# Reordering the start of a fused local-attention and ternary feed-forward kernel: both query blocks first, feed-forward weight ahead of the key weight, whole-tile exponentials

## The edit

The order of work in the start changes on every engine, as does the form of the exponentials of windows 0 to 2. TensorE first runs 14 products of a zeroed tile, and four more after each of the first four transposes; then queries of blocks 0 and 1, then keys of blocks 0 and 1. The weight tiles are read in another order: query weight (after input tile 2), feed-forward weight, key weight (after feed-forward tile 4), value weight, output weight; the input tiles 4 to 10 wait for other tiles than before. VectorE sums the feed-forward weight before it touches any scores, and makes its first four tiles ternary before the mask of window 0. For windows 0 to 2, instead of 16 exponentials with a bias and an accumulated sum each, VectorE subtracts the maximum from the whole tile, ScalarE takes one exponential of it, and VectorE sums it by head.

```diff
@@ sync @@
-            e.wait_ge(s_wq[4], 16)
+            e.wait_ge(s_wq[2], 16)
             x_load(4)
             x_load(5)
-            e.wait_ge(s_wq[7], 16)
+            e.wait_ge(s_wq[4], 16)
             x_load(6)
             x_load(7)
-            e.dma_start(mk[:, :], mk_h[:, :]).then_inc(s_mk, 16)
-            e.wait_ge(s_wk[5], 16)
+            e.wait_ge(s_wq[7], 16)
             for k in range(8):
                 e.dma_start(wf32[k], w_h["wft"][128 * k:128 * k + 128, :].rearrange(
                     "p (a n) -> p a n", a=2, n=512)).then_inc(s_wf[k], 16)
-            e.wait_ge(s_wv[0], 16)
+            e.dma_start(mk[:, :], mk_h[:, :]).then_inc(s_mk, 16)
+            e.wait_ge(s_wv[1], 16)
             x_load(8)
@@ gpsimd @@
+            e.wait_ge(s_x[2], 16)
             for c in range(8):
-                if c < 2:
-                    e.wait_ge(s_x[2 * c], 16)
                 e.dma_start(w_b["wq"][:, H * c:H * c + H], w_h["wq"][128 * c:128 * c + 128, :]).then_inc(s_wq[c], 16)
+            e.wait_ge(s_wf[4], 16)
             for c in range(8):
                 e.dma_start(w_b["wk"][:, H * c:H * c + H], w_h["wk"][128 * c:128 * c + 128, :]).then_inc(s_wk[c], 16)
-            e.wait_ge(s_wf[5], 16)
...
-                if k == 6:
-                    key_rows(2)
+            key_rows(2)
@@ tensor @@
+            def warm(n):
+
+                for _ in range(n):
+                    e.matmul(p_p[:, 1024:1536], en[0][:, 0:128], en[0][:, 0:512], start=True, stop=True)
+
+            e.wait_ge(s_warm, 1)
+            warm(14)
             for i in range(4):
                 xn_by_pe(i)
+                warm(4)
             for c in range(8):
                 q_job(0, c)
+                if c in (5, 6, 7):
+                    xn_by_pe(c - 1)
+            xn_by_pe(7)
+            for c in range(8):
+                q_job(1, c)
             for c in range(8):
                 k_job(0, c)
-                if c in (2, 4, 6):
-                    xn_by_pe(c // 2 + 3)
-            xn_by_pe(7)
-            scores(0)
-            for c in range(8):
-                q_job(1, c)
-                if c == 1:
-                    scores(1)
-            for c in range(8):
-                k_job(1, c)
                 if c == 1:
                     e.wait_ge(s_wsum, 1)
                     e.matmul(p_a[:, 512:513], ones[:, :], wab[:, 8:9], start=True, stop=True).then_inc(s_wtot, 1)
-                if c == 2:
-                    scores(2)
-                if c == 3:
-                    e_by_pe(0)
-            e_by_pe(1)
+            scores(0)
+            for c in range(8):
+                k_job(1, c)
+                if c in (1, 5):
+                    scores(1 + c // 4)
+            e_by_pe(0)
             v_job(0, 0)
             v_job(0, 1)
+            e_by_pe(1)
@@ vector @@
+            def shift(w):
+                m = sm[w % 2][0:ROW, :].rearrange("p (h n) -> p h n", h=16, n=BK)
+                e.wait_ge(s_nmx, w + 1)
+                e.tensor_tensor(m, m, nmx[w % 2][0:ROW, :][:, :, None].broadcast_to([ROW, 16, BK]),
+                                ALU.add).then_inc(s_shift, 1)
+
             def weights(w):
 
                 e.wait_ge(s_exp, w + 1)
+                if w < WHOLE:
+                    e.tensor_reduce(den[w % 2][0:ROW, :], sm[w % 2][0:ROW, :].rearrange(
+                        "p (h n) -> p h n", h=16, n=BK), AX.X, ALU.add).then_inc(s_den, 1)
+                    e.wait_ge(s_den, w + 1)
...
-            mask_max(0)
-            wf_abs(0)
-            wf_abs(1)
-            mask_max(1)
-            for k in range(2, 6):
+            for k in range(8):
                 wf_abs(k)
-            weights(0)
-            wf_abs(6)
-            wf_abs(7)
...
-            signs(0)
+            for k in range(4):
+                signs(k)
+                ternary(k)
+            mask_max(0)
+            shift(0)
+            signs(4)
+            mask_max(1)
+            shift(1)
+            ternary(4)
+            weights(0)
+            signs(5)
+            weights(1)
+            ternary(5)
             mask_max(2)
-            ternary(0)
-            signs(1)
+            shift(2)
             e_copy(0)
...
             stats(8)
-            signs(3)
+            weights(2)
             normalise(8)
-            ternary(3)
+            e_copy(1)
             stats(9)
-            signs(4)
-            e_copy(1)
-            ternary(4)
             normalise(9)
@@ scalar @@
+            def exp_whole(w):
+                m = sm[w % 2][0:ROW, :]
+                e.wait_ge(s_shift, w + 1)
+                e.activation(m, m, AF.Exp).then_inc(s_exp, 1)
...
+            for c in range(8):
+                q_evict(1, c)
             for c in range(8):
                 k_evict(0, c)
...
+            for c in range(8):
+                k_evict(1, c)
+                if c in (2, 4, 7):
+                    exp_whole(c // 3)
             root(8)
-            exps(*parts[17])
-            root(9)
             v_evict(0, 0)
             v_evict(0, 1)
+            root(9)
```

More of the change, by code:

```diff
@@ L32 @@
 NEG = -1.0e30
+WHOLE = 3
 TQB = BW * TQ
@@ L186, in build_program @@
                                                  sem("rec"), sem("en"))
-        s_xv = sem("xv")
+        s_xv, s_warm, s_shift, s_den = sem("xv"), sem("warm"), sem("shift"), sem("den")
         s_te, s_et, s_av, s_att, s_o, s_out, s_xrb = (sem("te"), sem("et"), sem("av"), sem("att"), sem("o"),
@@ L205, in k_done @@
             return (s_ka, 8 * b + c + 1) if b < 2 else (s_ke, 8 * (b - 2) + c + 1)
-        order = [("q", n) for n in range(8)] + [("k", n) for n in range(8)] + [("q", n) for n in range(8, 16)]
+        order = [("q", n) for n in range(8)] + [("q", n) for n in range(8, 16)] + [("k", n) for n in range(8)]
         order += [("k", n) for n in range(8, 16)] + [("v", 0), ("v", 1)]
@@ L678, in _ @@
             e.memset(cst[:, 1:2], -0.5).then_inc(s_cst, 1)
+            e.memset(en[0][:, :], 0.0).then_inc(s_warm, 1)
             e.memset(ones[:, :], 1.0)
-            e.memset(en[0][:, :], 0.0)
             e.memset(en[1][:, :], 0.0)
@@ L713, in _ @@
             e.wait_ge(s_wthr, 1)
-            signs(0)
+            for k in range(4):
[11 more added lines that the diff above has]
+            ternary(5)
             mask_max(2)
-            ternary(0)
-            signs(1)
+            shift(2)
             e_copy(0)
[L719 to L722, removed]
             stats(8)
-            signs(3)
+            weights(2)
             normalise(8)
-            ternary(3)
+            e_copy(1)
             stats(9)
-            signs(4)
-            e_copy(1)
-            ternary(4)
             normalise(9)
-            signs(5)
-            weights(2)
-            ternary(5)
             for s in range(NW):
@@ L744, in _ @@
                     mask_max(s + 2)
+                    if s + 2 < WHOLE:
+                        shift(s + 2)
                 if s == 0:
@@ L819, in v_evict @@
                 e.copy(v_sb[w % 2][:, 512 * j:512 * j + 512], p_p[:, bank:bank + 512]).then_inc(s_ve, 1)
+            def exp_whole(w):
+                m = sm[w % 2][0:ROW, :]
+                e.wait_ge(s_shift, w + 1)
+                e.activation(m, m, AF.Exp).then_inc(s_exp, 1)
             def exps(w, of):
+                if w < WHOLE:
+                    if of[0] == 3:
+                        exp_whole(w)
+                    return
                 e.wait_ge(s_nmx, w + 1)
@@ L841, in _ @@
                 q_evict(0, c)
+                if 3 <= c <= 6:
+                    root(c + 1)
+                if c in (6, 7):
+                    xnt_copy(c - 2)
+            xnt_copy(6)
+            xnt_copy(7)
+            for c in range(8):
+                q_evict(1, c)
             for c in range(8):
                 k_evict(0, c)
[L844 to L856, removed]
+            for c in range(8):
+                k_evict(1, c)
+                if c in (2, 4, 7):
+                    exp_whole(c // 3)
             root(8)
-            exps(*parts[17])
-            root(9)
             v_evict(0, 0)
             v_evict(0, 1)
+            root(9)
             for s in range(NW):
```

## The computation

```python
xn = layernorm(x)                         # x: [2, 16384, 1024], float32
q = xn @ w_q + b_q; k = xn @ w_k + b_k; v = xn @ w_v + b_v      # 16 heads of 64
scores = q . k[window of 7] / 8           # only valid neighbours
attn = softmax(scores) @ v[window]
scale = max(mean(abs(weight)), 1e-5)
w_t = clip(round(weight / scale), -1, 1) * scale                # ternary
out = x + attn @ w_o + b_o + xn @ w_t.T
```

## Baseline

| | before |
|---|---|
| measured, median | 689.29 us |
| the profiled execution | 689.08 us, span 687.5 us on its slowest core |
| TensorE busy | 633.1 us, 92% |
| VectorE busy | 398.6 us, 58% |
| ScalarE busy | 338.6 us, 49% |
| GpSimd busy | 186.9 us, 27% |

### One profiled run, no edit

The page is one execution under the profiler, slowest core; times in us unless marked ns, Lnnn a source line. Parts: engine busy times, 40 slices in busy tenths (PEclk is TensorE's granted clock), DMA queues, the critical chain, the costliest instruction groups (busy, mean ns, idle before and its releaser), DMA issues.

```text
span 687.5 us, 15729 instructions; the slowest of 8 cores (681.6 to 687.5 us)
## 1 busy us (share of the span) xinstructions
PE 633.1 (92%) x5511; PEld 323.0 (47%) x5578; DVE 398.6 (58%) x525; ACT 338.6 (49%) x1420; POOL 186.9 (27%) x169
## 2 busy tenths in 40 slices
PE   1989757899999999899999999999999999999987
PEld 1444324454555554455455554555544455554443
DVE  6038995655556665656666555555666644445541
ACT  3357826455554445464554554545554544446530
POOL 3103765022212223202222222212312222222421
PEclk9999998999999999999999999999999999999999
DMA  7998965122222212022122222222111111112113
GB/s 164 179 206 233 199 131 154 32 92 93 92 93 92 76 67 108 31 78 75 71 88 93 93 94 93 88 67 93 63 43 51 49 64 67 66 66 95 63 62 122
DMA packets 20396, 65.11 MB, mean 95 GB/s; under 512 B 2400, under 2 KB 2528, under 8 KB 20320
## 3 DMA queue, kind: packets, MB, share of 16 engines
q1 hardware_dynamic: 11888, 39.47, 17.8%
q0 software_dynamic: 8432, 24.65, 14.0%
HBM read 55.72 MB, written 16.78 MB: 105 GB/s over the span
## 4 chain that ended last, share of the span: by engine, by line
PE 81%; DMA 5%; DVE 5%; issue 4%; ACT 2%; POOL 1%; SPq 0%; DVEq 0%; ACTq 0%; POOLq 0%
PE p_p L473 16%; PE p_p L483 16%; PE p_p L417 16%; PE p_p L395 14%; PE p_p L404 14%; DMA wk_b<-wk 4%; PE p_t L385 2%; PE p_t L378 2%; PE p_a L457 2%; ACT sm L827 1%; DMA x<-x 1%; PE p_s L438 1%; DVE wft_b L670 1%; DVE xr L654 1%; DVE neg L665 1%
## 5 line engine op out<-in xcount | busy, mean ns | idle before, releaser
L827 ACT ACTIVATE sm<-sm,nmx 122x64 f32<-122x64 f32 x576 | 192.6, 337 | 52.4 <-DVE nmx L601 52.2
L288 POOL TENSOR_TENSOR xr<-xr,brow 128x1024 f32<-128x1024 f32 x32 | 75.0, 2342 | 270.6 <-DMA xr<-x 270.6
L417 PE MATMUL p_p<-wv_b,xv 128*128 128x512 bf16 x540 | 126.0, 387 | 7.3 <-issue 5.9
L404 PE MATMUL p_p<-xnt,wk_b 128*128 128x470 bf16 (+1 forms) x576 | 123.5, 359 | 2.9 <-DMA wk_b<-wk 2.9
L395 PE MATMUL p_p<-xnt,wq_b 128*128 128x464 bf16 (+1 forms) x576 | 123.3, 362 | 2.1 <-ACT xnt L790 2.1
L473 PE MATMUL p_p<-wft_b,xnt 128*128 128x512 bf16 x511 | 120.7, 379 | 2.8 <-ACT v L819 1.9
L819 ACT CAST v<-p_p 128x512 bf16<-128x512 f32 x72 | 41.1, 574 | 163.9 <-PE p_p L417 163.7
L483 PE MATMUL p_p<-wo_b,att 128*128 128x512 bf16 x482 | 119.0, 379 | 2.5 <-DVE att L644 1.0
L827 ACT ACTIVATION_READ_ACCUMULATOR sm<-sm,nmx 122x1 f32 x576 | 109.1, 189 | 0.0
L654 DVE TENSOR_TENSOR xr<-p_p,xr 128x512 f32<-128x512 f32 x64 | 44.2, 691 | 92.2 <-PE p_p L483 89.3
L582 DVE TENSOR_SCALAR kt<-p_p,bias_sb 128x470 bf16<-128x470 f32 (+1 forms) x56 | 39.0, 697 | 97.4 <-PE p_p L404 97.4
(11 more groups left out here) (65 smaller groups left out, 463.2 us busy)
## 6 DMA issues: line engine op xcount, KB each, us to landing
xr<-x SPq DMA_DIRECT2D x32, 512.0 KB, 4.5
x<-x SPq DMA_DIRECT2D x31, 512.0 KB, 3.9
out<-xr POOLq DMA_DIRECT2D x31, 512.0 KB, 3.0
wq_b<-wq POOLq DMA_DIRECT2D x8, 256.0 KB, 9.6
wk_b<-wk POOLq DMA_DIRECT2D x8, 256.0 KB, 25.0
xnt<-wft SPq DMA_DIRECT2D x4, 512.0 KB, 8.6
wv_b<-wv POOLq DMA_DIRECT2D x4, 512.0 KB, 11.4
wo_b<-wo POOLq DMA_DIRECT2D x4, 512.0 KB, 26.2
```

Of the source, the lines that this page charges most:

```text
L288: e.tensor_tensor(xr[t % NR][:, :], xr[t % NR][:, :], brow[:, :], ALU.add).then_inc(s_xrb, 1)
L404: op = e.matmul(p_p[:, bank:bank + n_k(b)], w_b["wk"][:, c * H + 128 * k:c * H + 128 * k + 128], xcols(k, TQB * b, n_k(b)), start=(k == 0) ...
L417: op = e.matmul(p_p[:, bank:bank + 512], xv[w % 2][:, 3 * BK * k + BK * par:3 * BK * k + BK * par + 2 * BK], w_b["wv"][:, 4096 * par + 512 ...
L827: op = e.activation(m[0:ROW, BK * h:BK * h + BK], m[0:ROW, BK * h:BK * h + BK], AF.Exp, bias=nmx[w % 2][0:ROW, h:h + 1], accum_out=den[w % ...
```

## Expected

The steady part was taken as bound by TensorE, the later half of the first 125 us mostly by VectorE. Thresholds 18 to 19.5 us earlier against about 14.5 us more VectorE work: 689.3 - 5 = 684, predicted 684.3 us, range 679.5 to 688.5.

## Timing with the edit

Change in run time: +1.7%.

The changed kernel takes 700.61 us where the kernel before takes 689.2 us: a ratio of 1.0169, with a 95% interval of 1.0146 to 1.0191. It is 11.4 us slower; 684.3 us was forecast. Times are medians of all executions; an execution disturbed on one die (here one of four, 762.04 us) counts in them, but not in the ratios.

A forecast was written before the change was run, and what follows sets the result against it.

The forecast's parts named there:

- 18 to 19.5 us earlier: Start, VectorE: the feed-forward weight's thresholds were to be known some 18 to 19.5 us before the constant's 71.77 us.
- 3.5 to 5 us for the end of this stretch: VectorE, thresholds to the normalisation at 107.80 us: this stretch was to end 3.5 to 5 us earlier.
- VectorE sets the end of the start: First 125 us, later half: TensorE waits mostly for VectorE, directly or through ScalarE; second attention product waits 4.03 us.
- The size of the added work: VectorE behind the thresholds: moved mask-and-maximum pairs and weights plus six new operations, 4.9 + 2 + 7.5, about 14.5 us.
- thresholds at 52 to 54 us: Start: feed-forward weight read by 48 us, sum added on TensorE after both query blocks and two key jobs.
- The reads were put at 48 us: Start, weight reads: query weight and eight input tiles by 32 us, feed-forward weight by 48 us.
- 36 + 14.5: VectorE from thresholds to normalisation: 36 us of work without a gap before, plus about 14.5 us added.
- The zero products were priced: First queries on TensorE: a raised clock saves perhaps 2 us, mostly ending in the wait for input tiles 6 and 7.
- The warning about ScalarE: ScalarE in the start: evictions of the values stand behind the third whole-tile exponential, taking back some of the time freed.
- The other side: Start: key weight or feed-forward sum late, thresholds at 60 us, stretch end 110.5 us, kernel 692 us; slower had 0.09.

## Review

### Why the prediction was wrong

The forecast was 684.3 us, 5 us faster; the kernel takes 700.61 us, 11.4 us slower. The main cause is VectorE's work in the start. The changed kernel puts 14.7 us more of it between the thresholds of the feed-forward weight and the normalisation of the eleventh input tile (tile 10), and the thresholds come only 4.3 us earlier to pay for it, at 67.5 in place of 71.8 us. About 18 to 19.5 us earlier was forecast. (Of its own 3.5 to 5 us for the end of this stretch the forecast took the 5; that is small beside the miss.)

- **That VectorE sets the end of the start was right.** With six VectorE operations of about 1.25 us taken out of the changed kernel (the maximum not subtracted, the weights not divided by their sum) it took 693.41 us, 7.2 us less. With the whole-tile exponentials alone put into the kernel before, it took 696.92 us against 690.64, 6.9 us more by the ratio, with TensorE's order untouched. So the exponentials in three steps make some 7 of the 11.4 us.

- **The size of the added work was right, the gaps in it were missing.** About 14.5 us were forecast, 14.7 us measured. Time without work in the stretch also grew, from 1.5 to 4.4 us: 26 gaps in place of 10, nearly all of 0.1 to 0.2 us, and one of 0.95 us for ScalarE. Most of this isn't due to the six operations, as 3.75 us are left without them; what it is due to in the new order wasn't tried. So from the thresholds on, the stretch is 53.6 us long in place of 36.0.

- **The step that failed first was "thresholds at 52 to 54 us".** They came at 67.5 us. The sums over the feed-forward weight were complete at 53.9 us, early enough for 54 to 55 us. (The reads were put at 48 us; with tiles 4 to 7 read early VectorE waited for the last tile of this weight until 51.6 us.) But the product that adds them is in TensorE's order behind both query blocks, and the second queries began at 48.4 us, not at about 37, which 52 to 54 us implied (12.6 us of queries and two key jobs of 3.3 us stand between). They need input tiles 4 to 7. The chain of the changed kernel shows how these arrive:

```profile
12.60 8.08 DMA wq_b<-wq
20.75 10.05 DMA sm<-x
30.89 1.30 DVE bst L566 x2
...
34.25 1.29 DVE bst L566 x2
...
41.23 1.29 DVE bst L566 x2
```

  Tile 4 is read only once a query-weight tile has landed, takes 10.05 us beside the rest of that weight, and then each tile passes through statistics, root and normalisation before the next begins: 3.34 us a tile at best, 13.8 us from tile 4's landing to the end of the last normalisation. I had priced the landing and not this chain. In the kernel before it ran more slowly still (20.1 us, 32.60 to 52.72), but among key jobs of the first block, which didn't need it. With tiles 4 to 7 read and placed earlier the constant behind the thresholds was read 7.2 us earlier, and the kernel took 694.27 us.

- **The step that failed behind it, and weighs more: the stretch was taken as fixed work that slides with its start.** With tiles 4 to 7 read early and the product moved forward, the thresholds' constant was read at 53.4 us, as forecast, and the kernel took 696.05 us, still slower than before: that wins back 4.6 of the 16.3 us between forecast and result (5.0 by ratios). From the thresholds to the normalisation the forecast had 36 + 14.5, 50.5 us; in this kernel it was 62.3 us, of which VectorE worked 51.5 and stood 10.8, 6.55 of them waiting for the scores of window 0. These need the first keys, which now come behind both query blocks. In the changed kernel the first scores come at 77.58 us; in the kernel before they came here:

```profile
53.51 0.43 PE L438 MATMUL p_s<-kt,qt 64*58 64x64 bf16 x32
```

  In the kernel before VectorE did the masks of windows 0 and 1 and the first weights while the feed-forward weight was still landing. The time of four kernels goes with the start of window 0's mask: at 82.2 us (the changed kernel) it is 700.61, at 77.1 (product moved forward alone) 696.59, at 76.7 (both) 696.05, at 75.0 (early tiles alone) 694.27 us; the two in the middle can't be told apart. Of the 11.4 us, the six operations don't explain about 4 us (693.41 us without them, a ratio of 1.0056). They belong to the new order of work, of which no run separates the parts further.

- **The zero products were priced about right.** The first 48 query products took 9.60 us, and 12.10 us without them: 2.5 us where perhaps 2 were forecast. That this is the clock is read from durations: eight transposes before them took 0.61 us with zero products and 1.01 us without, as they do later at a granted clock of 1.00 and of 0.50, while the granted clock in the profile is 1.00 there in both kernels. Without them the kernel took 700.33 us against 700.61: the gain ended in waits for input tiles, first of all for tile 4, where I had named 6 and 7. No part of the loss is shown to be theirs.

- **The warning about ScalarE held, but it is small.** Its third whole-tile exponential waits 8.38 us for VectorE, and the evictions of the values stand behind it:

```profile
104.92 1.06 ACT L835 ACTIVATE sm<-sm 122x1024 f32<-122x1024 f32 x1 [8.38 <-DVE sm L612]
...
107.69 1.05 ACT L830 CAST v<-p_p 128x512 bf16<-128x512 f32 x2
```

  TensorE stands 2.51 us for them before the first attention product, at 109.10 us. VectorE has no wait of this length in the stretch; its longest is 0.95 us. What it costs the kernel was not tried alone.

- **The other side was named, with late thresholds, but from another cause.** If the reads of the key weight or the sums came late, thresholds at 60 us were to give 692 us. It was neither of them but TensorE's order. The kernel landed beyond that, with thresholds at 67.5 us and 3 us of gaps on top. By the same sum, 67.5 + 53.6 is 121.1 in place of 107.8: 13.2 us by the rows, of which 1.8 are given back later. I had given a slower kernel a chance of 0.09, because I put a bound on the reads and none on TensorE's queue.

The Trainium skill, page Perfetto Trace Analysis, section Optimizing Scalar/DVE Operations, says that grouping into larger operations can raise throughput if the engine is saturated. The traces agree as to ScalarE's own time: 16 exponentials of a window start some 0.33 us apart, 5.3 us, and the whole tile takes 1.05 us. But in the kernel before ScalarE was busy for 16.89 of the 36.03 us from the thresholds to the normalisation and wasn't the limit there, and the price, about 2.5 us a window, fell on VectorE, busy for 34.49 us of them.

### What to carry to other kernels

Moving work from one engine to another pays only if the one that receives it has room in that very stretch: look at the busy time of the window, not of the whole span. Before counting on data that arrives earlier, follow the one small instruction that releases its users, and read what stands ahead of it in its own engine's order. And a stretch that is full of work isn't a fixed block: work that filled the time of a transfer adds to the path when it is moved behind it, and it can bring waits of its own along.

### What the runs showed that I had not expected

Simple VectorE operations stretch beside GpSimd. In the changed kernel the comparison of a feed-forward tile with a threshold, at L680, takes 0.81 us alone, and 2.62 us at 78.09 us, beside this GpSimd operation:

```profile
77.49 2.66 POOL L317 TENSOR_TENSOR wft_b<-wft_b,neg 128x1024 bf16<-128x1024 bf16 x1
```

It ends at 80.71 us, 0.56 us after the GpSimd operation (80.15 us). The Trainium skill, page SBUF — State Buffer, section Who interferes with whom, calls the port pair that both share an exclusive lock: the one that comes second waits until the first is done. The trace agrees with a wait of this kind, as far as the rough times of GpSimd show it. Both kernels have these: the 18 operations that make tiles 0 to 5 ternary on VectorE take 18.69 us before and 19.47 us after, so they explain 0.8 us of the 14.7 at most.

A wait also costs behind its end. With input tiles 4 to 7 read early, 3.13 us of waiting for the key weight were followed by 16 products in 6.18 us in place of 3.34, at a granted clock of 0.53 of full speed in that stretch, mostly the lower of TensorE's two levels (1.2 GHz, not 2.4): the wait cost nearly twice its length.
